# A four-layer sequence kernel: fills moved between engines, the second unit's first maxima moved forward, expert outputs handed over by tile

### What is the reference?

```python
x = _layernorm(x + mamba(x))                 # L0_attn_ref: projections, causal conv, SSD scan, gate, norm
x = _layernorm(x + latent_attention_moe(x))  # L0_ffn_ref, below
x = _layernorm(x + flow_attention(x))        # L1_attn_ref
x = _layernorm(x + ternary_mlp(x))           # L1_ffn_ref
...
# in L0_attn_ref (layernorm with ln_g and ln_b at its end):
y = _ssd(x * dt[..., None], dt * a, B, C)
y = y + x * D[None, None, :, None]
out = y @ W_out
...
# in L0_ffn_ref: 16 heads of 8, latent of 64, 4 experts, hidden 512
latent = layernorm(x @ Wdkv.T, ln_g, ln_b)
scores = jnp.einsum('bhqd,bhkd->bhqk', q, k) / np.sqrt(HEAD_DIM)
scores = jnp.where(causal, scores, -jnp.inf)
attn = jax.nn.softmax(scores, axis=-1)
...
h = jax.nn.relu(jnp.einsum('btd,ehd->bteh', x, W1) + b1)
y = jnp.einsum('bteh,edh->bted', h, W2) + b2
return jnp.einsum('bted,bte->btd', y, onehot)
```

### Which lines change?

1. Fills at the start: the zero fill of the value stack (`vst`) is cut in two, one half on VectorE and one on GpSimd, and stands behind the fill of the key stack; the zero fill of the early queries goes from GpSimd to ScalarE (a multiplication by 0).
2. The sum of x and the norm's bias (`xb`) goes from GpSimd in the second scan to VectorE in the first, and the side work of VectorE in the second scan (`DVE_SETUP0`) is spread otherwise.
3. The maxima: the first eight of the second unit are issued right behind `turn(0)`, with three steps of `setup(1)` among them, in place of behind the first steps of the exponentials; VectorE's latent norm of half 1 (`DVE_SETUP1`) goes behind them, and the second unit's shift is placed before the queries of half 1 are written out.
4. The last expert's outputs of the second half go to a bank for each tile, and VectorE adds, takes statistics and hands over its normalized rows tile by tile.
5. Counts of `warm` matmuls change: 10 to 20 before the carry sums, 11 new ones behind them, 24 and 8 to 18 and 0 in the second scan, 26 to 34 before the first maxima.

```diff
@@ -368,7 +368,7 @@
             stream.insert(min(last + 1 + TURN_LAG, len(stream)), (n, None))
         steps = [(n, (3, 3, 6)[k] * (W - q0)) for n in range(UNITS) for j, q0 in exps[n // NG] for k in range(3)]
         needed = {n: stream.index((n, None)) + 1 for n in range(1, UNITS)}
-        schedule, now, free, issued = [], 0, 0, 0
+        schedule, now, free, issued = [-1] * EARLY, 0, 0, EARLY
         for k, (n, cost) in enumerate(steps):
             now += cost
             due = needed.get(n + 1, 0) if k + 1 < len(steps) and steps[k + 1][0] > n else 0
@@ -621,6 +621,8 @@
                         pe.wait_ge((first_loaded if g == 0 else stack_loaded)[hf], 16 * 2 * 2)
                     t, part, h0, heads, width = items[hf][m]
                     k, over = max_uses[before(n, items) + m]
+                    if n == 1:
+                        warm(WARM_SECOND.get(m, 0), TURN)
                     after(pe, max_read, over)
                     tile = hf * G + t
                     diag = part * 512 + width == (tile + 1) * P
@@ -749,6 +751,8 @@
                 nc.tensor.matmul(ps[:, 5, 0:TILES * NH], past[:, :], flat, start=True, stop=True)
                 nc.tensor.matmul(ps[:, 5, TILES * NH:2 * TILES * NH], ones[:, :], flat, start=True, stop=True)\
                     .then_inc(carry_sum, 1)
+                for _ in range(WARM_SPREAD):
+                    nc.tensor.matmul(ps[:, IDLE, 0:P], ones[:, :], ones[:, :], start=True, stop=True)
                 decays(0, 0)
                 finish(scan(0, True))
                 side = follow(leave(0, True), setup(0))
@@ -768,9 +772,12 @@
                 finish(first_maxima())
                 warm(WARM_TURN)
                 turn(0)
-                for _ in range(3):
-                    next(side)
-                weave(follow(*(exponentials(n) for n in range(LAST))), (side, PE_SETUP1), (later_maxima(), schedule))
+                ahead = later_maxima()
+                for k in range(EARLY):
+                    if k in PE_FRONT1:
+                        next(side)
+                    next(ahead)
+                weave(follow(*(exponentials(n) for n in range(LAST))), (side, PE_SETUP1), (ahead, schedule))
                 finish(side)
 
                 pe.wait_ge(max_read, before(UNITS, items))
@@ -894,7 +901,7 @@
                     yield
                     yield from split(1)
                     act.wait_ge(v_done, i + 1)
-                    act.wait_ge(v_padded, 2)
+                    act.wait_ge(v_padded, 3)
                     nc.scalar.copy(vst[:, i * G:(i + 1) * G, :, 0:AD].rearrange("p t h d -> p (t h) d"),
                                    ps[:, SETUP[i][2], :].rearrange("p (k d) -> p k d", d=AD)).then_inc(v_ready, 1)
                     yield
@@ -919,6 +926,9 @@
                         if m == 0 and n > 0:
                             keep(n - 1)
 
+                nc.scalar.mul(early_queries[:, :].rearrange("p (a b) -> p a b", b=P),
+                              ones[:, :].unsqueeze(1).to_broadcast([P, early_queries.shape[1] // P, P]), 0.0)\
+                    .then_inc(stacks_set, 1)
                 mamba.wait(act)
                 nc.scalar.activation(a_log[:, :], a_log[:, :], ACT.Exp).then_inc(dt_act, 1)
                 for n in range(2):
@@ -965,11 +975,9 @@
             @block.gpsimd
             def _(pool):
                 nc.gpsimd.memset(pre[:, :, 0:TAPS - 1], 0.0).then_inc(tail_kept, 1)
-                nc.gpsimd.memset(vst[:, :, :, :], 0.0).then_inc(v_padded, 1)
-
                 nc.gpsimd.memset(kst[:, :, :, :].rearrange("p e k l -> p (e k l)").bitcast(F32), BF16_ONES)\
                     .then_inc(stacks_set, 1)
-                nc.gpsimd.memset(early_queries[:, :], 0.0).then_inc(stacks_set, 1)
+                nc.gpsimd.memset(vst[:, TILES // 2:, :, :], 0.0).then_inc(v_padded, 1)
                 mamba.wait(pool)
                 pool.wait_ge(x_loaded, 16)
 
@@ -990,10 +998,6 @@
                             carry[:, 0, CPS * i + b, :].unsqueeze(2).to_broadcast([P, NH, HD]), ALU.mult)
                     last.then_inc(xdd_ready, 1)
                     spread(i, 2)
-                    if i == 1:
-                        nc.gpsimd.tensor_tensor(xb[:, :, :], x_all[:, :, :],
-                                                ln_b[:, :].unsqueeze(1).to_broadcast([P, TILES, DM]),
-                                                ALU.add).then_inc(xb_ready, 1)
                     spread(i, 3)
 
                 def split(i, w):
@@ -1007,7 +1011,7 @@
                 pool.wait_ge(dt_ready, 1)
                 pool.wait_ge(carry_ready, 1)
                 scan(0)
-                pool.wait_ge(v_padded, 1)
+                pool.wait_ge(v_padded, 2)
                 nc.gpsimd.memset(vst[:, :, :, AD], 1.0).then_inc(v_padded, 1)
                 scan(1)
                 split(0, 0)
@@ -1073,6 +1077,10 @@
                         if c == 0:
 
                             last.then_inc(mix_ready, 1)
+                            dve.wait_ge(x_loaded, 16)
+                            nc.vector.tensor_tensor(xb[:, :, :], x_all[:, :, :],
+                                                    ln_b[:, :].unsqueeze(1).to_broadcast([P, TILES, DM]),
+                                                    ALU.add).then_inc(xb_ready, 1)
                             for _ in range(CONV_AT[0]):
                                 next(ahead, None)
                             dve.wait_ge(new_done, 1)
@@ -1269,6 +1277,7 @@
                         back[:, :, :, 0:AD], rec[:, :, :].unsqueeze(3).to_broadcast([P, 4, 4, AD]), ALU.mult)\
                         .then_inc(o_read, 1)
 
+                nc.vector.memset(vst[:, 0:TILES // 2, :, :], 0.0).then_inc(v_padded, 1)
                 mamba.wait(dve)
                 nc.vector.memset(state[:, 0, :], 0.0).then_inc(state_ready, 1)
                 conv = convolve(0)
@@ -1331,9 +1340,9 @@
 
 STATES = 3
 
-CONV_AT = (1, 2, 2, 1)
+CONV_AT = (1, 2, 2, 0)
 RAW_CONV, DT_CONV = 2, 2
-WARM_FIRST, WARM_CARRY = 20, 10
+WARM_FIRST, WARM_CARRY, WARM_SPREAD = 20, 20, 11
 
 
 
@@ -1345,14 +1354,15 @@
 ROTATE = (1, 2, 3)
 PE_SETUP0 = (1, 2, 7, 8, 8)
 PE_SETUP1 = (3, 5, 8)
+EARLY, PE_FRONT1 = 8, (0, 4, 7)
 ACT_SETUP0 = (4, 4, 4, 4)
 ACT_SETUP1 = (1, 3, 5, 8, 9, 12, 16)
-DVE_SETUP0 = [k for k, n in ((3, 6), (4, 6), (5, 8), (6, 5), (7, 5), (8, 5), (15, 12)) for _ in range(n)]
+DVE_SETUP0 = [k for k, n in ((3, 6), (4, 6), (5, 3), (6, 1), (7, 6), (8, 6), (9, 7), (15, 12)) for _ in range(n)]
 DVE_LEAVE1 = [k for k in range(24, 35)]
-DVE_SETUP1 = [0, 0, 0, 0, 1, 1, 1, 1, 2, 2, 2, 2]
-SP_AT = (1, 2)
-
-PE_EXPERTS0, ACT_EXPERTS0, PE_TERNARY = (4, 7, 15, 17, 20, 22), (7, 21, 28), (23,)
+DVE_SETUP1 = [5, 6, 7, 8, 9, 9, 10, 10, 11, 11, 12, 12]
+SP_AT = (2, 2)
+
+PE_EXPERTS0, ACT_EXPERTS0, PE_TERNARY = (4, 7, 15, 17, 20, 22), (7, 21, 28), (27,)
 PE_EXPERTS1, ACT_EXPERTS1 = (0, 1, 8, 10, 12, 13), (2, 5, 7)
 DVE_EXPERTS1 = [k for k, n in ((2, 3), (3, 3), (4, 3), (5, 2), (7, 6), (10, 1)) for _ in range(n)]
 PE_FLOW0, ACT_FLOW0 = (8, 10, 11, 13, 15, 17), (3, 4, 5, 6, 7)
@@ -1360,7 +1370,8 @@
 
 
 WARM = (32, 0, 0, 27)
-WARM_SCAN, WARM_LATENT, WARM_KEYS, WARM_MAXIMA, WARM_TURN = (0, 24, 8), 26, 4, (26, 2), 12
+WARM_SCAN, WARM_LATENT, WARM_KEYS, WARM_MAXIMA, WARM_TURN = (0, 18, 0), 26, 4, (34, 2), 12
+WARM_SECOND = {}
 
 SHIFTS = 2
 
@@ -1442,6 +1453,7 @@
 
 
     FRONT, HIDDEN, OUT = (3, 5), (0, 1, 2, 4), (6, 7)
+    LAST_OUT = (7, 0, 1, 2)
     HB = HID // P
     BLOCKS = NE * HB
 
@@ -1508,6 +1520,9 @@
         nc.tensor.matmul(wide, self.onehotT[:, :], self.b2[:, :], start=True, stop=True).then_inc(self.b2_done, 1)
         yield
 
+    def last_out(self, t):
+        return self.ps[:, self.LAST_OUT[t], 0:P]
+
     def tensor_steps(self, pe, s):
 
         nc, HB = self.nc, self.HB
@@ -1516,12 +1531,16 @@
             after(pe, self.h_act, 8 * s + 2 * e + 2)
             after(pe, self.h_dve, 8 * s + 2 * e + 2)
             after(pe, self.y_read, 4 * s + max(e - 1, 0))
+            apart = s == STEPS - 1 and e == NE - 1
             for t in range(G):
+                out = self.last_out(t) if apart else self.bank(self.OUT, e)[:, t * P:(t + 1) * P]
                 for k in range(HB):
-                    last = nc.tensor.matmul(self.bank(self.OUT, e)[:, t * P:(t + 1) * P],
-                                            self.hs[e % 2][:, k, t * P:(t + 1) * P], self.w2[:, e, k, :],
+                    last = nc.tensor.matmul(out, self.hs[e % 2][:, k, t * P:(t + 1) * P], self.w2[:, e, k, :],
                                             start=(k == 0), stop=(k == HB - 1))
-            last.then_inc(self.y_done, 1)
+                if apart:
+                    last.then_inc(self.y_done, 1)
+            if not apart:
+                last.then_inc(self.y_done, 1)
 
         self.late.wait(pe)
         for n in range(self.BLOCKS):
@@ -1629,22 +1648,38 @@
             if n in (9, 13):
                 take(n // self.HB - 2)
```

(34 more changed lines are left out.)

### What does the profiler show before the change?

How to read it: one execution, slowest core, us unless ns; L and a number is a source line. 1 busy time by engine, 2 the same in 40 slices (tenths; PEclk the granted TensorE clock), 3 DMA queues, 4 the chain that set the end, 5 groups by cost and what they waited for, 6 DMA issues and landing times.

```text
span 400.1 us, 6097 instructions; the slowest of 8 cores (392.2 to 400.1 us)
## 1 busy us (share of the span) xinstructions
PE 351.3 (88%) x2321; PEld 209.0 (52%) x2321; DVE 266.7 (67%) x733; ACT 165.1 (41%) x331; POOL 44.9 (11%) x35
## 2 busy tenths in 40 slices
PE   8969979599368297999999989989999999989993
PEld 7454466366245144454434433443567867859962
DVE  0887979968744957799999991525155462455566
ACT  1685661025001236455554647959512024214150
POOL 8534143016000202000000000000000000000000
PEclk9979989699869679999999999999999999999998
DMA  7920000015580343400000000000000000000000
GB/s 212 304 69 0 1 2 0 2 35 153 169 221 4 119 118 118 121 2 0 3 3 0 2 0 2 0 2 2 0 2 0 2 0 2 0 1 2 2 0 26
DMA packets 12075, 17.02 MB, mean 43 GB/s; under 512 B 1040, under 2 KB 10896, under 8 KB 11664
## 3 DMA queue, kind: packets, MB, share of 16 engines
q1 hardware_dynamic: 11904, 16.17, 14.0%
q10 hardware_dynamic: 144, 0.48, 0.3%
HBM read 11.60 MB, written 4.98 MB: 41 GB/s over the span
## 4 chain that ended last, share of the span: by engine, by line
PE 62%; DVE 24%; ACT 5%; issue 4%; DMA 3%; POOL 1%; DVEq 0%; SPq 0%; ACTq 0%
DVE neg L1204 12%; PE front_psum L684 7%; PE front_psum L1521 7%; PE front_psum L1530 7%; PE front_psum L708 5%; PE front_psum L630 5%; PE front_psum L462 4%; DVE shared L1042 2%; PE front_psum L729 2%; DMA k_parts<-xbc 2%; ACT shared L916 2%; DMA kst<-k_parts 1%; DVE shared L1040 1%; PE front_psum L712 1%; PE front_psum L475 1%
## 5 line engine op out<-in xcount | busy, mean ns | idle before, releaser
L1204 DVE TENSOR_REDUCE neg<-front_psum 128x1 f32<-128x512 f32 (+3 forms) x152 | 92.4, 654 | 22.9 <-PE front_psum L633 20.2
L916 ACT ACTIVATE shared<-front_psum 128x512 f32<-128x512 f32 (+3 forms) x192 | 81.7, 498 | 61.8 <-PE front_psum L712 45.2
L684 PE MATMUL front_psum<-shared,vst 128*32 128x512 f32 (+3 forms) x384 | 40.9, 498 | 0.2 <-ACT zs L905 0.2
L630 PE MATMUL front_psum<-kst,late_queries 128*128 128x512 bf16 (+3 forms) x128 | 37.7, 343 | 1.2 <-DVE neg L1204 0.6
L708 PE MATMUL front_psum<-late_queries,kst 128*128 128x512 bf16 (+3 forms) x128 | 33.6, 341 | 1.1
L630 PE MATMUL front_psum<-kst,qst 128*128 128x128 bf16 (+3 forms) x64 | 18.9, 338 | 17.8 <-DMA kst<-k_parts 9.5
L462 PE MATMUL front_psum<-latent_bf_constants 128*128 128x384 bf16 x181 | 33.1, 331 | 0.0
L1521 PEld LDWEIGHTS front_psum<-moe_late_constants,qst 128*128 128x128 f32 x256 | 29.4, 192 | 2.9 <-issue 2.7
L1521 PE MATMUL front_psum<-moe_late_constants,qst 128*128 128x128 f32 x256 | 29.8, 275 | 0.0
L1530 PE MATMUL front_psum<-ta,moe_constants 128*128 128x512 f32 x64 | 29.8, 595 | 0.0
L633 PE MATMUL front_psum<-latent_bf_constants 128*128 128x128 bf16 x128 | 25.9, 230 | 0.0
(11 more groups left out here) (392 smaller groups left out, 569.3 us busy)
## 6 DMA issues: line engine op xcount, KB each, us to landing
q_parts<-xbc SPq DMA_DIRECT2D x6, 384.0 KB, 2.6
k_parts<-xbc SPq DMA_DIRECT2D x6, 384.0 KB, 5.7
kst<-k_parts SPq DMA_DIRECT2D x4, 432.0 KB
latent_constants<-in_latent SPq DMA_DIRECT2D x1, 1377.5 KB, 12.9
moe_constants<-in_moe SPq DMA_DIRECT2D x1, 1358.5 KB, 16.4
moe_late_constants<-in_moe_late SPq DMA_DIRECT2D x1, 1024.0 KB, 11.7
qst<-q_parts SPq DMA_DIRECT2D x2, 432.0 KB
late_queries<-q_parts SPq DMA_DIRECT2D x2, 432.0 KB
```

The lines of the kernel that those rows point to most:

```text
L630: last = nc.tensor.matmul(out, qst[hf][:, e, pair, t * P:(t + 1) * P], kst[:, e, pair, part * 512:part * 512 + width], start=True, stop=no ...
L684: last = nc.tensor.matmul(ps[32 * c:32 * c + 32, ACC, q0:512], vst[:, j, 4 * g + c, :], pt[:, u % 2, c, q0:512], start=(j == 0), stop=(m = ...
L916: nc.scalar.activation(pt[:, u % 2, c, q0:512], ps[:, bank, q0:512], ACT.Exp, scale=float(AD) ** -0.5).then_inc(exp_done, 1)
L1204: nc.vector.tensor_reduce(neg[:, n % 2, part, at:at + (heads - 1) * G + 1:G], ps[:, max_uses[u][0], 0:heads * width].rearrange("p (c w) -> ...
```

### How long did it take before?

| what | value |
|---|---|
| time, median of 3 runs | 401.86 us (400.06 to 406.75) |
| profiled execution, its own time | 402.02 us |
| its span (slowest of 8 cores) | 400.1 us (cores: 392.2 to 400.1) |
| PE busy | 351.3 us (88%) |
| PE weight loads busy | 209.0 us (52%) |
| DVE busy | 266.7 us (67%) |
| ACT busy | 165.1 us (41%) |
| POOL busy | 44.9 us (11%) |
| chain that ended last | PE 62%, DVE 24%, ACT 5%, issue 4%, DMA 3%, POOL 1% |

### Faster or slower?

New time over old: 1.0145, so slower.

The changed kernel takes 410.04 us (median of 4 runs, 405.6 to 443.1) beside 403.02 us before (4 runs, 400.06 to 406.75; three of them are those of the table above). The ratio is 1.0145 with a 95% interval of 1.0086 to 1.0204: the change makes the kernel slower by about 1.5%.

A forecast was written before the change was run, and what follows sets the result against it. No single engine was taken to bound the kernel; the change acts at four places, each with its own limit. 2.0 + 2.3 + 3.5 + 0.4 = 8.2 us, from 401.9 to 393.7 us, 8 times in 10 between 389 and 399.5 us.

The forecast's parts named there:

- start: Kernel start: GpSimd's fill gone frees some 3 us, mostly eaten; the clock between 25 and 30 us leaves 2.0 us.
- second scan: Second scan: moving GpSimd's sum for the norm away from a small VectorE operation of 2.26 us gives 2.3 us.
- maxima: Behind the first shift: eight maxima fill VectorE's wait of 4.87 us; counted 3.5 us, as TensorE is nearly full afterwards.
- end of the experts: Behind the experts: outputs by tile gain VectorE over 1 us, but TensorE idles only 0.39 us there: 0.4 us.
- my own stated risk: Warm matmuls delay the carry sums without raising the clock; later latent norm holds up half 1's keys; about 404 us.
- the clock's gain: Between 25 and 30 us: new warm matmuls fill TensorE's wait; at full clock its 4.6 busy us would halve.

### Why was the prediction wrong?

I forecast 393.7 us with a range of 389 to 399.5 us; it became 410.04 us, slower by 1.45% in place of faster by 2%. I had counted four gains (start 2.0, second scan 2.3, maxima 3.5, end of the experts 0.4 us). That is 16.3 us too little; by an estimate from the profiles about half of it, 7.6 us, is the main cause below, and the rest are gains that didn't arrive. The end of the experts came; the start and the second scan came to almost nothing, the maxima had the wrong sign, and the largest item was not in the sum at all.

**The main cause: a fall of TensorE's clock in the flow attention, which the sum didn't have.** In the changed kernel the granted clock went from 1.00 to 0.50 (2.4 to 1.2 GHz) on 5 of 8 cores, for 13.7 to 17.1 us, 5.9 to 6.0 us behind that layer's first product of 48 columns, while TensorE was busy without a pause. From that product to the end the slowest core took 45.6 us; before the change it was 38.0 us. That is 7.6 of the 8.6 us between the two profiled spans. The code of this stretch is unchanged. In the kernel before, one core of eight had a fall there, 10.2 us behind the product and of 6.8 us, and it was not the slowest.

Two things together brought it. The first is the run of narrow products: with eight 384-column matmuls put between them no core's clock fell, and the kernel took 403.9 us, about the time of the kernel before on that chip (403.68 and 404.81 us). The second is the moment: with the same eight matmuls ahead of the layer, 1.3 us of delay, one core fell in place of five or four, and the kernel took 405.95 us. The moment can be read as the distance from the last rise of the clock to the first narrow product. Over two profiles of the changed kernel all seven cores at 198.83 to 198.88 us fell, and the five at 198.68 to 198.79 us didn't; of the other four, those at 185.46 and 219.41 us fell and those at 200.89 and 217.99 us didn't. With the wide matmuls between, three cores at 198.84 to 198.88 us kept their clock. In the kernel before, this distance was 217.5 to 218.1 us on the seven cores without a fall. The change moved it twice: moving the maxima ahead of the exponentials put the last rise later (157 to 165 us on seven of eight cores, before 137 to 144 us); this part alone on the kernel before gave a distance of 200.96 to 201.15 us on six cores and no fall on any. Then the gains behind it (1.7 and 0.6 us, below) brought the product nearer. By what the chip decides at such a distance stays open; that some hundredths of a us part the cores that fell from those that didn't shows that it was luck, bad luck here, on which side the kernel came to lie. It isn't shown either that only narrow products can bring such a fall: no run put other work in their place.

The step that failed was to reason stage by stage as if a stage that the diff leaves alone kept its time. The sum used the clock only at waits, where it had been low before.

On the clock the Trainium skill says ("TensorE: Matmul & The Clock Gate", What's actually happening) that activity releases the throttle and idleness brings it back. The low clock behind real waits agrees with that: on core 1 after, TensorE waits 4.37 us in the second scan and the clock is 0.50 for the 6.8 us from 75.2 us on. But at 370 us here the engine's busy time was 5.00 of 5.00 us and the clock was 0.50, so in this case busy time alone did not keep it, and the measurement decides.

**The maxima ahead of the exponentials: wrong sign.** The step was: VectorE waits 4.87 us, eight maxima fill that wait, so 3.5 us are won. The wait was filled (0.72 us are left). But the eight scores, with the second half's latent and query products among them, now stand ahead of the exponentials' scores in TensorE's order, and two of the scores wait for VectorE (0.46 and 0.43 us); so the exponentials began 7.1 us behind the turn in place of 4.3 us. With this part alone on the kernel before, half 1's first scores came 3.6 us later behind the turn; with it undone in the changed kernel, 4.1 us earlier.

Whether the 2.8 us were won back hung on the clock. Over the five profiles of kernels with the maxima ahead (40 cores), 31 cores had a second stretch at 0.50, of 6.8 to 13.7 us, before half 1's first scores, and took 73.9 to 76.5 us from the turn to these. Eight had none: seven of them took 70.6 to 72.0 us, as in the kernel before (71.0 to 72.2 us), and one, where TensorE waited 2.7 us for the DMA of a shift, 74.3 us. The last core had a short one of 3.4 us later on and took 75.7 us. Without this part no core has the second stretch. So filling the wait gave back what the later start had cost and no more, and the low clock that came with it, some 3 to 5 us more, made it a loss. Why the clock fell a second time on most cores stays open: cores 3 and 5 of the changed kernel had the same waits ahead of it, and only core 5 lost its clock.

**The start: the gains came, and were spent again.** I expected 2.0 us. VectorE's first two convolution steps did go from 4.90 to 0.98 us once GpSimd no longer filled beside them, and the clock between 25 and 30 us was 1.00 in place of 0.50. But 20 warm matmuls in order (4.63 us) now stand ahead of the carry sums, so whatever delays their start delays the sums. TensorE waits for the first weights for a time that differs between cores (0.46 us on core 3 after, 2.68 us on core 2). Before, this was hidden in a wait ahead of the sums, which came at 21.4 to 21.6 us on all cores. After, they came at 21.6 to 24.9 us. From the sums to the second scan the median core took 29.1 in place of 30.3 us, and began it at 51.7 in place of 51.9 us: 0.2 us, not 2.0. This was my own stated risk, the delay by warm matmuls; I had let the clock's gain outweigh it. The Trainium skill states ("SBUF — State Buffer", Who interferes with whom) that GpSimd and VectorE block each other when a VectorE operation such as tensor_scalar runs in a mode that takes the ports they share. The two steps of 4.90 us beside the fill of 3.79 us and 0.98 us without it agree.

**The second scan: the stall went, the time didn't.** I expected 2.3 us from moving GpSimd's sum away. The small VectorE operation beside it went from 2.26 to 0.56 us. Yet from the second scan's first transposes to the first attention scores the median core took 58.5 us, before 58.1. TensorE's wait of 4.4 to 4.7 us, which had stood ahead of a short group of the scan, now stood right ahead of the latent and query products of the attention, and these ran behind it at the lower clock. Core 1 of the kernel after, TensorE:

```profile
74.58 0.63 PE L571 MATMUL front_psum<-mamba_constants,xbc 128*128 128x128 f32 x4 [4.37 <-issue]
...
77.75 1.97 PE L583 MATMUL front_psum<-latent_constants,pre 128*128 128x64 f32 x8
79.51 3.21 PE L588 MATMUL front_psum<-pre,latent_constants 128*128 128x512 f32 x4
```

Before, these two groups took 1.10 and 1.94 us, 2.1 us less. But the low clock was not new: before, core 1 had 6.8 us of it too, from 70.3 us on, with other groups under it. The cores differ: from the last of those transposes to GpSimd's first split of queries and keys, the four cores with one stretch of 3.4 us at 0.50 around 75 us (3, 5, 6, 7) took 34.1 to 34.7 us, those with 6.8 or 10.2 us (0, 1, 2, 4) 36.3 to 36.6 us; before it was 35.3 to 36.8 us. So the gain came where the low clock was short. That this is the whole account is argued from these rows and was not tried: the fewer warm matmuls of this scan (18 and 0 in place of 24 and 8) and the other order of VectorE's side work both belong to it.

**The end of the experts: right.** I expected 0.4 us, since 32 warm matmuls stay. TensorE's pause of 0.39 us is gone, and from the last first-layer product of the experts to the first 48-column product it took 18.2 in place of 18.8 us, with this part alone on the kernel before too.

**A gain that I left out.** The matmul for the ternary weights' sums was moved from step 23 to 27 of the last units. Before, TensorE waited 1.4 us for it (for VectorE's sums); after, it doesn't. From the last maximum to the last scores it is 43.3 in place of 45.0 us, the only gain of more than 1 us that reached the flow attention.

### What carries over to other kernels?

Look at the granted clock in every stage, the unchanged ones too, and on every core: here a stage that keeps TensorE busy with narrow products lost its clock by the moment at which it came, and a change 200 us earlier moved that moment; a few wide products between them kept it. Before filling an engine's idle time, ask what the filling pushes back in the order of every engine that it touches: here it delayed the exponentials by 2.8 us to fill a wait of 4.87 us, and brought a second fall of the clock. Warm matmuls ahead of work whose inputs arrive at varying times turned a hidden variation into a delay of the chain.

### What did the runs show of the hardware?

The clock fell to 0.50 with TensorE busy for 5.00 of 5.00 us, in a stretch of 48-column float32 products with a weight load ahead of each. It stayed low for 13.7 to 17.1 us on the cores of the changed kernel, and two groups of these products had means of 344 and 405 ns in place of 275 and 271. Over two profiled executions of the changed kernel the fall began 5.7 to 6.0 us behind the first such product on nine of sixteen cores. All seven cores of these with 198.83 to 198.88 us between the last rise of the clock and that product fell; with eight 384-column matmuls between the products, three cores at 198.84 to 198.88 us didn't. Behind the first turn of the attention a second stretch at 0.50, on one of two cores with the same waits ahead of it, came with 3.4 us more up to half 1's first scores (74.7 and 71.3 us). A multiplication by 0 of 4096 columns on ScalarE took the place of a fill of 3.79 us on GpSimd, and VectorE's float32 operation on 512 columns went from 4.90 us for two to 0.49 us each.
